# Unread weight products around a held batch's score blocks, and a regrouped start of the last cross attention

**Trace summary.** One profiled execution on the slowest core, in us unless ns is written; L12 is line 12 of the kernel. 1 busy time (PEld: TensorE's weight loads), 2 busy tenths in 40 slices (PEclk: granted clock), 3 DMA queues, 4 the chain that ended last, 5 costly groups with the idle time before them and its releaser, 6 DMA issues. The chain is left out here.

```text
span 667.8 us, 9519 instructions
## 1 busy us (share of the span) xinstructions
PE 588.5 (88%) x3347; PEld 325.6 (49%) x3347; DVE 416.6 (62%) x868; ACT 383.8 (57%) x686; POOL 91.4 (14%) x98
## 2 busy tenths in 40 slices
PE   8388899989999788999999999388888958998997
PEld 7022233222334445889998995112222325645886
DVE  6677776668722734645654227879999256746774
ACT  4167776767765246757664441346989733686631
POOL 7111100110001000800000000399000030000000
PEclk9689999999999579999999996659999977999999
DMA  6362200731073200200000000000000001100000
GB/s 176 82 80 39 73 1 2 95 69 30 1 316 62 34 1 9 116 1 1 1 1 1 15 3 0 0 0 2 2 2 2 1 1 56 45 4 1 0 17 17
DMA packets 14978, 22.69 MB, mean 34 GB/s; under 512 B 3716, under 2 KB 10100, under 8 KB 14548
## 3 DMA queue, kind: packets, MB, share of 16 engines
q1 hardware_dynamic: 13108, 15.54, 10.9%
q10 hardware_dynamic: 1824, 6.55, 2.7%
HBM read 9.99 MB, written 0.52 MB: 16 GB/s over the span
## 5 line engine op out<-in xcount | busy, mean ns | idle before, releaser
L536 DVE TENSOR_REDUCE negmax<-ps 128x2 f32<-128x1024 f32 x96 | 114.2, 1220 | 36.5 <-PE ps L467 36.1
L583 ACT ACTIVATE probs<-ps 128x512 f32<-128x512 f32 x192 | 105.8, 598 | 37.8 <-PE ps L486 36.1
L583 ACT ACTIVATE probs_q<-ps,score_scale 128x512 f32<-128x512 f32 x128 | 78.2, 687 | 15.9 <-PE ps L486 14.5
L1964 PEld LDWEIGHTS ps<-experts,hid 128*128 128x128 f32 x640 | 82.6, 191 | 6.9 <-issue 1.0
L1964 PE MATMUL ps<-experts,hid 128*128 128x128 f32 x640 | 84.0, 275 | 0.0
L536 DVE TENSOR_REDUCE negmax_q<-ps 128x2 f32<-128x1024 f32 x64 | 74.9, 1218 | 6.6 <-PE ps L467 5.9
L2040 ACT ACTIVATE hid<-ps 128x512 f32<-128x512 f32 x80 | 46.7, 598 | 45.6 <-PE ps L896 45.5
L896 PE MATMUL ps<-experts,wfc 128*128 128x512 f32 x156 | 49.3, 424 | 0.0
L467 PE MATMUL ps<-gated 64*128 64x512 bf16 x128 | 28.3, 419 | 19.2 <-DMA gated<-parts 7.9
L2134 DVE SCALAR_TENSOR_TENSOR x_tok<-ps,comb,x_tok 128x128 f32<-128x128 f32 x64 | 18.0, 343 | 43.2 <-PE ps L1964 43.2
L486 PE MATMUL ps<-quantised 32*128 32x512 bf16 x128 | 38.4, 405 | 3.2 <-ACT probs_q L583 1.0
(11 more groups left out here) (396 smaller groups left out, 958.2 us busy)
## 6 DMA issues: line engine op xcount, KB each, us to landing
experts<-in_L_ffn_Wfc_dram ACTq DMA_DIRECT2D x1, 2560.0 KB, 10.1
experts<-in_L_ffn_Wproj_dram ACTq DMA_DIRECT2D x1, 2560.0 KB, 16.0
gated<-parts SPq DMA_DIRECT2D x18, 128.0 KB, 2.5
q_wide<-parts SPq DMA_DIRECT2D x6, 256.0 KB, 5.7
k_wide<-parts SPq DMA_DIRECT2D x6, 256.0 KB, 7.6
q_wide<-parts SPq DMA_DIRECT2D x12, 128.0 KB, 3.6
k_wide<-parts SPq DMA_DIRECT2D x12, 128.0 KB, 3.5
qs_x<-crossing SPq DMA_DIRECT2D x5, 256.0 KB, 2.9
```

The costliest lines, as they stand in the source:

```text
L536: nc.vector.tensor_reduce(maxima, scores, AX.X, ALU.max, negate=True).then_inc(self.a_max_done, 1)
L583: nc.scalar.activation(self.probs[0:size, g % self.P_SLOTS, :], ps[0:size, self.B_BANK + g % self.B_SLOTS, :], ACT.Exp, scale=scale).then_ ...
L1964: last = nc.tensor.matmul(K.ps[:, y_bank(g), i * P:(i + 1) * P], hid[:, m % SLOTS, i * P:(i + 1) * P], wproj[:, FT * e + f, :], start=(f = ...
```

**Timings so far.**

| | us |
|---|---|
| median of 3 runs | 669.84 (668.92 to 670.2) |
| time of the profiled execution | 669.52 |
| its span, first to last instruction | 667.8 |
| mean granted TensorE clock | 0.928 |
| TensorE matmul busy | 588.5 (88%) |
| VectorE busy | 416.6 (62%) |
| ScalarE busy | 383.8 (57%) |
| GpSimd busy | 91.4 (14%) |

**Task.**

```python
# layer 0 attention, per batch
causal_ctx = mha(h, h, ca_Win, ca_bin, ca_Wout, ca_bout, 4)
ctx = ctx * (1.0 - CAUSAL_W) + causal_ctx * CAUSAL_W
meta_ctx = mha(ctx, ctx, mc_Win, mc_bin, mc_Wout, mc_bout, 4)
ctx = ctx * (1.0 - META_W) + meta_ctx * META_W
x = x + ctx @ Wo + bo
...
# layer 1 attention: everything quantised over the whole tensor
out = softmax(fake_quant(q) @ fake_quant(k).T * scale) @ fake_quant(v)
x = x + fake_quant(out) @ fake_quant(proj_w).T + proj_b    # min and max of all of out
# layer 1 cross attention, 16 heads of 8 channels, 77 context rows
q = (layernorm(x) @ Wq + bq).reshape(B, N, 16, 8)
k = (y @ Wk + bk).reshape(B, M, 16, 8)
attn = softmax(q @ k.T / sqrt(8))
```

**Patch.** It has two parts.

In layer 0's attention, K steps are put around the A blocks of batch 1's meta attention: 18 products are named (the profile counts two matmul instructions for each), and as a K turns on the `busy` count of 1, each A block after the first gets one more until the next V.

Around the last cross attention: most of the minimum and maximum of the attention's output is taken at unit 122 of the quantised attention, into columns that one last reduction joins with the rest; the projection's bias is added to x after the second evacuation and no longer before the spread; the first keep_busy has 4 unread products instead of 6; the query weights and their bias are permuted once, by GpSimd and a product with a permuted identity in the experts' stage, so that the query projection is one product of 128 columns instead of four of 32; the stacking DMAs are split by side, and the jobs of the first side wait for its DMAs only; GpSimd's constants for the expert stage wait for the layer norm.

```diff
@@ -1031,7 +1031,7 @@
         Q = QuantTiles(K, sb)
-        X = CrossTiles(K, sb, W, row, y_ft)
+        X = CrossTiles(K, sb, W, row, y_ft, columns_sb)
         with ExitStack() as st:
@@ -1357,14 +1357,16 @@
     X = WideCross
-    extras["held", held] = [("H", 17, 0), ("D", 0, 0)]
+    extras["after", ("E", held - 1, 0)] = [("K", 2, 6)]
+    extras["held", held] = [("H", 17, 0), ("K", 3, 6), ("D", 0, 0)]
     extras["after", ("A", held, 0)] = [("D", 0, 1)]
-    extras["after", ("A", held, 1)] = [("D", 0, 2)]
+    extras["after", ("A", held, 1)] = [("K", 2, 6), ("D", 0, 2)]
     extras["after", ("A", held, 2)] = [("X", 0, X.NORM)]
     extras["after", ("A", held, 3)] = [("X", 0, X.NORMED)]
-    extras["after", ("A", held + 1, 0)] = [("X", 0, X.TURN)]
-    extras["after", ("A", held + 1, 1)] = [("X", 0, X.Q)]
-    extras["after", ("A", held + 1, 2)] = [("X", 0, X.SCORES)]
+    extras["after", ("A", held + 1, 0)] = [("K", 4, 6), ("X", 0, X.TURN)]
+    extras["after", ("A", held + 1, 1)] = [("K", 2, 6), ("X", 0, X.Q)]
+    extras["after", ("A", held + 1, 2)] = [("K", 2, 6), ("X", 0, X.SCORES)]
+    extras["after", ("A", held + 1, 3)] = [("K", 3, 6)]
     extras["end"] = [("D", 1, 0)]
@@ -1806,15 +1808,17 @@
-    def __init__(self, K, sb, W, row, y_ft):
-        keys = NB * CTX_LEN
+    def __init__(self, K, sb, W, row, y_ft, columns):
+        keys, at = NB * CTX_LEN, COLUMNS.index("L1_xattn_bq")
+        self.q_bias_given = columns[:, at:at + 1]
         self.K, self.W, self.row, self.y_ft = K, W, row, y_ft
...
         self.parts = sb("parts_kx", [P, 2, keys], F32R)
-        self.n = {x: K.sem("kx_" + x) for x in ("made", "projected", "full", "first", "second", "v_out", "stacked")}
+        self.by_jobs, self.q_bias = sb("weights_by_jobs", [P, 2, P]), sb("bias_by_jobs", [P, 1])
+        self.n = {x: K.sem("kx_" + x) for x in ("made", "projected", "full", "first", "second", "v_out", "stacked", "spread")}
@@ -1839,13 +1843,25 @@
                              stop=True, skip_group_check=True).then_inc(self.n["projected"], 1)
+        pe.wait_ge(self.n["spread"], 4)
+        nc.tensor.matmul(K.ps[:, bank, 192:193], self.by_jobs[:, 1, :], self.q_bias_given, start=True, stop=True,
+                         skip_group_check=True).then_inc(self.n["projected"], 1)
...
         K, nc = self.K, self.K.nc
-        act.wait_ge(self.n["projected"], 3)
+        act.wait_ge(self.n["projected"], 4)
         product, bias = K.ps[:, bank, 0:NB * CTX_LEN], self.bias("L1_xattn_bk")
         nc.scalar.activation(self.full[:, :], product, ACT.Identity, bias=bias).then_inc(self.n["full"], 1)
+        nc.scalar.copy(self.q_bias[:, :], K.ps[:, bank, 192:193]).then_inc(self.n["spread"], 1)
         nc.scalar.activation(self.parts[:, HIGH, :], product, ACT.Identity, bias=bias).then_inc(self.n["first"], 1)
+
+    def spread_weights(self, pool, weights):
+
+        for i, w in enumerate((weights, self.K.ident)):
+            for f in range(2):
+                self.K.nc.gpsimd.tensor_copy(
+                    self.by_jobs[:, i, 64 * f:64 * (f + 1)].rearrange("p (s d g) -> p s d g", s=4, g=2),
+                    w[:, :].rearrange("p (d f g s) -> p f s d g", f=2, g=2, s=4)[:, f]).then_inc(self.n["spread"], 1)
@@ -2069,6 +2085,7 @@
             X.constants(pool)
+            X.spread_weights(pool, W["L1_xattn_Wq"])
             X.split(pool)
@@ -2278,6 +2295,10 @@
+    def extra_vector(self, dve, step):
+        if step[0] == "N":
+            self.outputs.first_ends(dve, *self.free_at["T", step[1], 0][1])
+
@@ -2312,7 +2333,10 @@
-    def __init__(self, K, row, Q, tok_a, ft_a, o_ints, out_range, spread_out, n, chain, tokens_done):
+    LAST = 96
+
+    def __init__(self, K, row, Q, tok_a, ft_a, o_ints, out_range, spread_out, n, chain, tokens_done, ends):
+        self.ends = ends
         self.K, self.row, self.Q, self.tok_a, self.ft_a, self.o_ints = K, row, Q, tok_a, ft_a, o_ints
@@ -2342,15 +2366,29 @@
+    def ends_of(self, at, tokens):
+        nc, chain, t = self.K.nc, self.chain, slice(at * TPB, (at + 1) * TPB)
+        chain(nc.vector.tensor_reduce(self.ends[:, 0, t], tokens, AX.X, ALU.min, negate=True))
+        chain(nc.vector.tensor_reduce(self.ends[:, 1, t], tokens, AX.X, ALU.max))
+
+    def first_ends(self, dve, sem, value):
+
+        dve.wait_ge(sem, value)
+        self.ends_of(0, self.tok_a[:, 0:TPB, :])
+        self.ends_of(1, self.tok_a[:, TPB:NT, 0:self.LAST])
+
+    def add_bias(self, dve):
+        for b in range(NB):
+            tiles = self.K.x_tok[:, b * TPB:(b + 1) * TPB, :]
+            bias = self.row["L1_attn_proj_b"].unsqueeze(1).broadcast_to([P, TPB, D])
+            self.K.nc.vector.tensor_tensor(tiles, tiles, bias, ALU.add).then_inc(self.n["bias_added"], 1)
+
     def find_range(self, dve):
-        K, nc, n, chain = self.K, self.K.nc, self.n, self.chain
+        nc, chain = self.K.nc, self.chain
         dve.wait_ge(*self.tokens_done)
-        flat = self.tok_a[:, :, :].rearrange("p t d -> p (t d)")
-        self.range.reduce(chain, flat).then_inc(self.spread.reduced, 1)
-        for b in range(NB):
-            tiles = K.x_tok[:, b * TPB:(b + 1) * TPB, :]
-            nc.vector.tensor_tensor(tiles, tiles, self.row["L1_attn_proj_b"].unsqueeze(1).broadcast_to([P, TPB, D]),
-                                    ALU.add).then_inc(n["bias_added"], 1)
+        self.ends_of(2, self.tok_a[:, TPB:NT, self.LAST:D])
+        nc.vector.tensor_reduce(self.range.tile[:, 0:2, 0], self.ends[:, :, :], AX.X, ALU.max) \
+            .then_inc(self.spread.reduced, 1)
         ends = self.spread.vector(dve, chain).rearrange("p (e a) -> p e a", e=2)
@@ -2379,6 +2417,7 @@
     tops = sb("tops", [6, 7], F32)
+    out_ends = sb("out_ends", [P, 2, 3 * TPB], F32)
     x_range = Ranges(nc, sb("x_range", [P, 6, 1], F32, st), 1)
@@ -2407,11 +2446,13 @@
     att = QuantAttention(K, "attq", jobs, 2, 8, *attention_buffers(sb, "q", st), evacuate_on_vector=True,
-                         extras={g: [("K", 1, 1)] for g in range(105, 128, 2)}, busy=(0, 0, 1))
+                         extras={**{g: [("K", 1, 1)] for g in range(105, 128, 2)}, 122: [("N", len(jobs) - 2, 0)]},
+                         busy=(0, 0, 1))
...
     outputs = QuantOutputs(K, row, Q, tok_a, ft_a, o_ints, out_range, spread_out, n, chain,
-                           att.free_at["T", len(jobs) - 1, 0][1])
+                           att.free_at["T", len(jobs) - 1, 0][1], out_ends)
+    att.outputs = outputs
     K.sem.release(done_sems)
@@ -2711,12 +2752,13 @@
     mparts = sb("mparts_x", [TPB * 4, 5, 2, P], F32R, st)
-    s = {k: [K.sem(f"x1_{k}{b}") for b in range(NB)] for k in ("projected", "high", "low", "stacked")}
-    bias = X.bias("L1_xattn_bq")
+    s = {k: [K.sem(f"x1_{k}{b}") for b in range(NB)] for k in ("projected", "high", "low", "stacked", "stacked_late")}
+    bias = X.q_bias[:, :]
     jobs = [CrossJob(X.q, X.k, X.v, 32, list(range(g, g + 4)), 8, b, [(0, NK)], b * S, b * CTX_PAD, tok_a, 8.0 ** -0.5,
...
         jobs[4 * b].after = [(s["stacked"][b], 48)]
+        jobs[4 * b + 2].after = [(s["stacked_late"][b], 48)]
     extras = {at: [("Y", 0, step)] for at, step in ((24, tail.TURN), (25, tail.UP_A), (26, tail.UP_B), (28, tail.DOWN))}
@@ -2734,23 +2776,27 @@
-    def load(eng, b, which):
+    def load(eng, b, side, which):
+
+        rows = slice(64 * side, 64 * (side + 1))
         for c in which:
...
             eng.wait_ge(s[("high", "low")[part]][b], 1)
-            eng.dma_start(as_f32(X.q[c::4, :, half(b)]), as_f32((q_high, q_low)[part][:, half(b)])) \
-                .then_inc(s["stacked"][b], 16)
+            eng.dma_start(as_f32(X.q[c::4, 2 * side:2 * side + 2, half(b)]), as_f32((q_high, q_low)[part][rows, half(b)])) \
+                .then_inc(s[("stacked", "stacked_late")[side]][b], 16)
     with nc.Block() as block:
...
         def _(sp):
-            load(sp, 0, (0, 2))
-            load(sp, 1, (0, 1, 2))
+            load(sp, 0, 0, (0, 2))
+            load(sp, 0, 1, (0, 2))
+            load(sp, 1, 0, (0, 1, 2))
+            load(sp, 1, 1, (0, 1, 2))
             att.sync(sp)
...
             outputs.spread_range(pe)
-            keep_busy(K, 6, 6)
+            keep_busy(K, 6, 4)
             for b in range(NB):
@@ -2760,7 +2806,7 @@
                 pe.wait_ge(ln.h_ready, b + 1)
-                interleaved(nc, K.ps[:, 4 + b, :], W["L1_xattn_Wq"], K.h_ft[:, half(b)], STRIP_SIDES) \
+                nc.tensor.matmul(K.ps[:, 4 + b, :], X.by_jobs[:, 0, :], K.h_ft[:, half(b)], start=True, stop=True) \
                     .then_inc(s["projected"][b], 1)
@@ -2776,13 +2822,15 @@
                 if b == 0:
-                    load(act, 0, (1,))
+                    load(act, 0, 0, (1,))
                     ln.evacuate(act, 1)
+                    load(act, 0, 1, (1,))
             nc.scalar.activation(K.warm[:, :], K.eps[:, :], ACT.Exp)
...
         def _(pool):
+            pool.wait_ge(ln.xn_ready, NT)
             ready.make(nc.gpsimd, pool)
```

(1 more changed line is left out.)

**Estimate beforehand.** The prediction took two stretches to be bound by a serial chain over TensorE, VectorE and ScalarE, not one busy engine. From 669.8 it took 2 for the clock and 3.5 before the last cross attention: 664.3 us, range 660.8 to 668.2.

**Effect.** Run time went down by 0.77%.

| | before | after |
|---|---|---|
| median, us | 670.02 (4 runs, 668.92 to 671.47) | 665.19 (4 runs, 664.45 to 678.73) |
| ratio to before, 95% interval | | 0.9923 (0.9897 to 0.9949) |
| time of the profiled execution, us | 669.52 | 665.58 |
| its span, us | 667.8 | 663.4 |
| mean granted TensorE clock | 0.928 | 0.936 |

The change makes the kernel 0.8% faster, about 5 us. Some executions of each kernel are over 1.5% slower than its fastest (678 us and more for the changed kernel; in two traced ones, its second trace and the one with the bias adds put back, the clock was low for some 50 us more in the quantised attention): the ratios leave these out, the medians and their ranges do not.

A forecast was written before the change was run, and what follows sets the result against it.

The forecast's parts named there:

- the deduction for delayed blocks: Around batch 1's meta blocks: the fills delay blocks in order, so a gain of 2 us was taken, not 4.9.
- The limit of 4.9: Low-clock stretch at batch 1's meta blocks: VectorE has 12.11 of 17 us to do, so at most about 4.9 return.
- 3.5 us: Before the last cross attention: the saving from all terms there together, 3.5 us.
- The two passes over the output become one short one: Before the last cross attention: both passes take 2.4 us and become about 0.6, saving 1.8 us.
- The bias adds held the spread back: Before the last cross attention: two adds, 2.48 us, hold the next reduction until 547.41; moving them saves about 1.8 us.
- a cost of 0.3 us: Before the last cross attention: GpSimd's constants, now beside the low parts, take 0.3 us.
- The adds cost 0.7 us in their new place: The bias adds return behind the second evacuation, partly beside the projection, costing 0.7 us.
- The query projection as one product: Before the last cross attention: the query projection of 1.53 us becomes one product pair, worth 0.6 us.
- the halved stacking: Before the last cross attention: stacking in halves gives an estimated 0.3 us.
- its way to a slower kernel: Clock falls all the same: 12.2 us of fill meet 6.8 idle, cost 5.4, giving 671.7 us; chance of slower 0.06.

**Why the prediction was right, and where its terms were off.**

The forecast was 664.3 us, with a range of 660.8 to 668.2; the kernel took 665.19 us against 670.02, a ratio of 0.9923. The direction was right, and so was the sum, the latter in part by luck: two of its terms were too small and a third was missing, and these offset each other. The kernel is faster for two reasons. Unread products hold TensorE at 2.4 GHz around the second batch's meta attention, where a stretch of 42.65 us at a mean clock of 0.72 became one of 37.27 us at 1.00. And the serial start of the last cross attention went from 30.82 to 26.43 us, mostly because its range is ready sooner. Of these 9.8 us the clock took back 4.5 elsewhere.

**Main cause, first half: the clock around the held batch's score blocks.** The prediction said that the unread products could keep the clock at 2.4 GHz there, that VectorE's 12.11 us of work in the 17 us at low clock limited the gain to 4.9 us, and it took 2 us because of the blocks that the products delay. With the products alone the kernel took 0.9945 of its time, 3.7 us less, and the granted clock between 216 and 246 us was 1.00 (0.62 between 215 and 245 us before). The stretch from the last copy ahead of the second batch's meta attention to the layer norm's transposes took 37.2 to 37.3 us in three traces with all 25 products and a mean clock of 1.00, 38.8 and 39.0 us in two more at 0.96, 39.6 us with five of the products at 0.87, and 41.15 and 42.65 us in two without any at 0.83 and 0.72. So where the clock holds, 4 to 5.4 us come back inside the stretch; the deduction for delayed blocks, from 4.9 to 2, was the step that failed. All 25 products take 6.2 us of TensorE at full clock, and the stretch still came down by about the whole 4.9. The limit of 4.9 was itself a little low: it counted 17 us at low clock, and the kernel before was at 0.50 from 239 to 246 us as well. With five of the 25 products the clock was lost at 228 us, at waits of up to 1.97 us. One trace without any product lost it at the same place, and the other already at 219 us, so nothing is shown for the five; with all 25 the clock held throughout in three traces and was lost in two from 232 us on, for a short time.

**Main cause, second half: the serial start of the last cross attention.** The prediction gave 3.5 us. With this part alone the kernel took 0.9961 of its time, 2.6 us less, and its trace shows 26.29 us from the last output of the quantised attention to the first exponential, against 30.82 before: 4.5 us. Point by point, from the traces of the kernel before and the changed one, where it is 4.4 us:
- *The two passes over the output become one short one, 1.8 us.* They took 2.47 us; the three short reductions that are left take 0.83 us from first start to last end. The first product of the spread came 1.6 us sooner; the term was right. The rest of the passes, 2.48 us of VectorE, moved into the quantised attention, which took 276.77 us after 276.69.
- *The bias adds held the spread back, 1.8 us.* With the adds put back but GpSimd's constants (the selects for the expert stage) kept away, the spread's second product came only 0.75 us later. From the last output to that product it was 6.57 us before and is 2.38 us: 4.2 us, of which the reductions are 1.6, the adds by themselves 0.75, and the rest, 1.8 us, goes with GpSimd's selects, which ran beside the adds (2.48 us in place of 1.28) and beside the 2x2 multiplication after them (0.81 in place of 0.22). All three traces with the old start have the longer times; no run moved GpSimd's constants alone. The prediction put the adds' whole length down to their place and gave moving GpSimd's constants a cost of 0.3 us, where it was a gain; this is the second step that failed. The Trainium skill, "SBUF — State Buffer", section "Who interferes with whom", says that a VectorE instruction with two inputs in SBUF contends with a GpSimd instruction that reads SBUF, over a pair of ports that the two engines share. The traces agree: the adds have two such inputs, and took 1.28 and 2.48 us without and with GpSimd's selects beside them.
- *The adds cost 0.7 us in their new place.* At most 0.2 us: VectorE had to wait for the projection anyway. The sum into x did come 0.86 us later after the spread than before (6.91 against 6.05 us), but because of the clock: the projection's sixteen instructions took 3.62 us in place of 1.95.
- *The query projection as one product, 0.6 us; the halved stacking, 0.3.* From its start to the first evacuation it went from 1.58 to 1.17 us (0.4), and from there to the first score product from 5.16 to 4.76 us (0.4). That is right in sum, but the second 0.4 is not shown to be the stacking's. In the kernel before, the first score product stood without a wait behind the second query projection (1.94 us) and six unread instructions (1.65 us) at a clock of 0.50; in the changed one it waited 0.97 us for the DMA at 1.00. Another 0.25 us, from there to the first exponential, is the clock's: the score product pair took 0.56 us in place of 0.81.

Together that is 4.2 less 0.86 for the projection, plus 0.4, 0.4 and 0.25: 4.4 us.

**What was missing: the clock fell at two places that the change does not touch.** In the profiled execution the two changed stretches gained 9.8 us, and 4.5 us went again: 1.6 us ahead of layer 0's experts and 2.9 us ahead of layer 1's, where the same instructions with the same waits ran at about 0.5 and not at 1.00. The prediction named a fall of the clock as its way to a slower kernel, but at the unread products and not at other places. It is not a fixed part of the change: at the end of layer 0 the same instructions lost the clock in one trace and kept it in another, a second trace of the changed kernel kept 1.00 at both, and with six more unread products in the gaps ahead of them both stretches took their old 6.92 and 5.96 us. That last kernel did not win the 4.5 us as a whole, though: its ratio was 0.9915 (0.9873 to 0.9957), and its profiled execution lost 5.2 us to a longer low clock in the quantised attention. Nor did any of the changed kernel's 14 executions, of which the quickest took 664.45 us. What decides in one execution whether the clock falls in such a stretch was not isolated, nor whether the new start makes the second fall likelier: without further products ahead of it, the clock fell ahead of layer 1's experts in three of four traces with the new start and in none of three with the old one. The Trainium skill, "TensorE: Matmul & The Clock Gate", Part 1, says that the monitor's window is free-running and does not start anew with a kernel, so that the point at which the clock rises at a kernel's start depends on where in the window the first product lands. That equal instructions with equal waits came out at both levels is in line with it; no run here varied that phase by itself.

**A third place, and the largest.** The prediction did not consider the quantised attention, which the change leaves as it was but for the passes moved into it. In the changed kernel's two traces it took 276.77 us at a mean clock of 0.93 and 292.17 us at 0.85. Its times have the same gap: 7 of 14 executions took 664.45 to 669.08 us, the other 7 678.44 to 681.52. The kernel before took at most 676.64 us in the 38 executions beside them, but over 674.9 us in 10 of 19 executions of another set, on another chip. So the ratio of 0.9923 holds for executions without that loss, and whether the change makes the loss more frequent stays open.

The two halves alone give -3.7 and -2.6 us, -6.3 in sum, and together -5.2; within the intervals they add up.

**What to carry to other kernels.**

Judge unread products by the stretch that they hold at full clock, along all its waits, and give them to the gaps in which another engine has the chain: here 25 of them took 6.2 us of TensorE's time and brought the chain 4 to 5.4 us, while with five the clock still fell, at the first longer waits behind them. Judge it from several traces, as the same stretch without any product took 41.15 and 42.65 us. When a serial stretch is shortened, look at what GpSimd does beside VectorE in it before pricing a VectorE instruction by its length. And when a forecast rests on a local gain, ask which later stretches run at full clock with gaps of half a microsecond between short bursts: they may fall in the next execution, and here they took back 4.5 of 9.8 us. Look at every execution's time before trusting a ratio of half a per cent: here the loss of the clock in one stage, 15 us, is three times the gain.

**What the runs showed of the hardware.**

- The clock is not a function of the program: the same instructions with the same waits ran at 1.00 and at 0.50. Without further unread products ahead of it, the stretch at the end of layer 0 took 6.92 or 6.93 us in four traces and 8.53 us in three; the one ahead of layer 1's experts took 5.96 or 5.97 us in four traces, and 8.31, 8.84 and 8.87 us in three.
- Two VectorE adds with both inputs in SBUF took 1.28 us in two places with GpSimd at rest, and 2.48 us beside GpSimd's selects; a 2x2 multiplication by VectorE took 0.22 and 0.81 us.
- Unread products of 128x128 took 0.25 us each at full clock and 0.49 at half, so such a product costs half as much where it holds the clock.
